# Linear-attention weights with two denominators: another order of the matmuls in a turn, three banks for the first score and one for the sum

**Trace summary.** One profiled execution on the slowest core, in us unless ns is written; L12 is line 12 of the kernel. 1 busy time (PEld: TensorE's weight loads), 2 busy tenths in 40 slices (PEclk: granted clock), 3 DMA queues, 4 the chain that ended last, 5 costly groups with the idle time before them and its releaser, 6 DMA issues. The chain is left out here.

```text
span 342.0 us, 4509 instructions; the slowest of 8 cores (335.0 to 342.0 us)
## 1 busy us (share of the span) xinstructions
PE 310.7 (91%) x1451; PEld 128.2 (37%) x1451; DVE 235.8 (69%) x536; ACT 242.5 (71%) x313; POOL 122.8 (36%) x119
## 2 busy tenths in 40 slices
PE   5696499998699999999799999999999999889995
PEld 2353112322122222232122233232443898654565
DVE  4695767763667666677886888788359678856733
ACT  2561789996689999999899989899388402611760
POOL 0141656656255567433434443434144202000000
PEclk9886589999899999999999999999999999989999
DMA  6565689583000100100000000010000000000001
GB/s 143 137 153 139 173 179 319 162 235 98 32 33 1 31 33 0 32 33 0 31 32 3 30 31 3 30 32 2 0 0 2 0 2 1 0 2 0 2 2 31
DMA packets 17786, 18.51 MB, mean 54 GB/s; under 512 B 2401, under 2 KB 14178, under 8 KB 17762
## 3 DMA queue, kind: packets, MB, share of 16 engines
q1 hardware_dynamic: 17762, 18.21, 19.7%
HBM read 13.23 MB, written 4.98 MB: 53 GB/s over the span
## 5 line engine op out<-in xcount | busy, mean ns | idle before, releaser
L687 POOL TENSOR_TENSOR r_m<-r_m,r_l 128x512 f32<-128x512 f32 x64 | 81.7, 1277 | 104.4 <-ACT r_l L827 104.4
L827 ACT ACTIVATE r_l<-r_l 128x1536 f32<-128x1536 f32 (+2 forms) x65 | 94.5, 1456 | 0.0
L850 DVE COPY r_m<-ps_second 128x512 f32<-128x512 f32 x64 | 44.2, 691 | 42.8 <-PE ps_second L714 38.6
L746 PE MATMUL ps_g<-r_m,kv 128*64 128x512 f32 x256 | 70.4, 629 | 0.0
L746 PE MATMUL ps_g<-r_l,kv 128*64 128x512 f32 x256 | 70.0, 625 | 0.0
L812 ACT ACTIVATE r_l<-ps_l 128x1024 f32<-128x1024 f32 x64 | 64.5, 1008 | 1.2 <-PE ps_l L714 1.2
L818 ACT ACTIVATE r_l<-r_l 128x512 f32<-128x512 f32 x64 | 40.3, 630 | 24.5 <-DVE r_l L858 24.4
L889 DVE TENSOR_TENSOR r_m<-r_l,ps_first 128x512 f32<-128x512 f32 x64 | 43.7, 682 | 6.1 <-ACT r_l L827 6.0
L858 DVE TENSOR_TENSOR r_l<-r_m,ps_first 128x512 f32<-128x512 f32 x64 | 43.9, 687 | 2.2
L714 PE MATMUL ps_first<-qk_st 64*128 64x512 bf16 x64 | 25.1, 392 | 13.4 <-DVE r_m L889 5.5
L714 PEld LDWEIGHTS ps_first<-qk_st 64*128 64x128 bf16 x64 | 5.9, 93 | 66.4 <-issue 65.4
(11 more groups left out here) (167 smaller groups left out, 318.0 us busy)
## 6 DMA issues: line engine op xcount, KB each, us to landing
rq_rep<-rq_scr SPq DMA_DIRECT2D x16, 256.0 KB, 3.4
qk_st<-qk_scr SPq DMA_DIRECT2D x3, 512.0 KB, 8.3
qk_scr<-parts SPq DMA_DIRECT2D x2, 672.0 KB, 4.6
qk_st<-qk_scr SPq DMA_DIRECT2D x1, 1024.0 KB, 7.6
qk_st<-qk_scr SPq DMA_DIRECT2D x6, 128.0 KB, 2.3
qk_st<-qk_scr SPq DMA_DIRECT2D x3, 256.0 KB, 4.4
qk_scr<-parts SPq DMA_DIRECT2D x2, 384.0 KB, 9.4
qk_scr<-parts SPq DMA_DIRECT2D x3, 224.0 KB, 4.9
```

The costliest lines, as they stand in the source:

```text
L687: nc.gpsimd.tensor_tensor(r, r, product[:, k % L_SLOTS, :], ALU.mult).then_inc(first_inverted, 1)
L746: last = nc.tensor.matmul(ps_g[a * KV:(a + 1) * KV, n % 2, :], kv[:, hp, a, j, :], r[:, a, :], start=j == 0, stop=j == SEQ_TILES - 1)
L827: nc.scalar.activation(r, r, ACT.Exp, scale=-1.0).then_inc(inverted, 1)
L850: nc.vector.tensor_copy(r_m[:, k % M_SLOTS, 0, :], ps_second[:]).then_inc(second_copied, 1)
```

**Timings so far.**

| what | number |
|---|---|
| time, median of 3 runs | 343.1 us |
| profiled execution, its own time | 343.75 us |
| its span (slowest core) | 342.0 us, cores 335.0 to 342.0 |
| busy: PE / ACT / DVE / POOL | 310.7 / 242.5 / 235.8 / 122.8 us |
| PE busy, 120 to 140 us | 20.00 of 20.00 us, granted clock 1.00 |
| ACT busy, 120 to 140 us | 19.01 of 20.00 us |
| PE busy and clock, 80 to 100 us | 16.16 of 20.00 us, clock 0.91 |
| a turn without a projection (58.88 to 61.69, ACT L818) | 2.81 us, ACT without idle time |
| a turn with one projection tile (135 to 138 us) | 3.08 us |
| a turn with two projection tiles (211 to 215 us) | 3.30 us |
| the loop, first ACT L818 to last ACT L827 | 43.60 to 240.86 us |

**Computes.**

```python
q = jax.nn.elu(q) + 1                      # 4 x 16 heads x 1024 tokens x 8
k = jax.nn.elu(k) + 1
rot_q = apply_rope(q)
rot_k = apply_rope(k)
attn_num = jnp.einsum('bhid,bhjd->bhij', rot_q, rot_k)
attn_denom = jnp.einsum('bhid,bhjd->bhij', q, k)
out = jnp.einsum('bhij,bhjd->bhid', attn_num / attn_denom, v)
return out.transpose(0, 2, 1, 3).reshape(B, N, D) @ w_out + b_out
```

**Patch.** The uses of a turn now stand together, then the scores l and m, then the projection. `ps_first` has three banks in place of two, with the scores still made two turns ahead; `ps_g` has one in place of two, so a round's first use waits for the rotation of the round before. VectorE does the rotation one turn earlier, ahead of the second reciprocal, and its copy of the second score straight after that reciprocal, ahead of the turn's other work. On the DMA queue the loads of `rq_rep` for rounds 2 and 3 come ahead of the later layers' weights, and that for round 4 after six of these.

```diff
+WEIGHTS_FIRST = 6
-ROTATE_TURN, PROJECT_TURN = 2, 3
-
-M_BANKS = 2
+ROTATE_TURN, PROJECT_TURN = 1, 3
+
+M_BANKS, M_AHEAD = 3, 2
-        ps_g = ctx.enter_context(nc.psum_tensor("ps_g", [P, 2, BLK], F32))
+        ps_g = ctx.enter_context(nc.psum_tensor("ps_g", [P, BLK], F32))
@@ sync
-            for dst, src in weight_loads:
+            for n in range(2, 4):
+                load_rq(n)
+            for dst, src in weight_loads[:WEIGHTS_FIRST]:
+                sp.dma_start(dst, src).then_inc(f.loaded, 16)
+            load_rq(4)
+            for dst, src in weight_loads[WEIGHTS_FIRST:]:
                 sp.dma_start(dst, src).then_inc(f.loaded, 16)
             stacks.wait_written(sp, 2, 1)
-            for n in range(2, ROUNDS):
+            for n in range(5, ROUNDS):
                 load_rq(n)
@@ tensor: use
-                    if n >= 2:
-
-                        pe.wait_ge(gq_ready, n - 1)
+                    if n >= 1:
+
+                        pe.wait_ge(gq_ready, n)
                 for a in range(2):
-                    last = nc.tensor.matmul(ps_g[a * KV:(a + 1) * KV, n % 2, :], kv[:, hp, a, j, :], r[:, a, :],
+                    last = nc.tensor.matmul(ps_g[a * KV:(a + 1) * KV, :], kv[:, hp, a, j, :], r[:, a, :],
@@ tensor: the turns
-            for k in range(-M_BANKS, len(TURNS) + LAG):
+            for k in range(-M_AHEAD, len(TURNS) + LAG):
 
                 if k >= LAG:
                     use_m(k - LAG)
+                    use_l(k - LAG)
                 if -1 <= k < len(TURNS) - 1:
                     l_score(k + 1)
-                if k >= LAG:
-                    use_l(k - LAG)
-                if k + M_BANKS < len(TURNS):
-                    m_score(k + M_BANKS)
+                if k + M_AHEAD < len(TURNS):
+                    m_score(k + M_AHEAD)
@@ vector
                 if k + 1 < len(TURNS):
                     multiply(k + 1)
 
+                n, i = TURNS[k]
+                if i == ROTATE_TURN and n >= 1:
+                    rotate(n - 1)
+
                 dve.wait_ge(inverted, k + 1)
                 nc.vector.tensor_tensor(r_m[:, k % M_SLOTS, 1, :], product[:, k % L_SLOTS, :],
                                         ps_first[:, k % M_BANKS, :], ALU.mult).then_inc(second_inverted, 1)
-                n, i = TURNS[k]
-                if i == ROTATE_TURN and n >= 1:
-                    rotate(n - 1)
+                if k + 2 < len(TURNS):
+                    copy_second(k + 2)
...
-                if k + 2 < len(TURNS):
-                    copy_second(k + 2)
```

More of the change, by code:

```diff
@@ L867, in rotate @@
                     dve.wait_ge(projected, n - GQ_SLOTS + 1)
-                nc.vector.tensor_tensor(gq[:, n % GQ_SLOTS, :], ps_g[:, n % 2, :], rq_rep[:, n % 2, :],
+                nc.vector.tensor_tensor(gq[:, n % GQ_SLOTS, :], ps_g[:], rq_rep[:, n % 2, :],
                                         ALU.mult).then_inc(gq_ready, 1)
```

**Outcome.** Faster: a run takes 5.0% less time than it did.

The kernel after takes 324.91 us (median of 4 runs, 323.75 to 327.14) against 343.1 us before; the ratio is 0.950, with a 95% interval of 0.944 to 0.956. The profiled execution took 324.39 us, and its cores spanned 317.8 to 322.6 us. The forecast was 329 us, range 324.5 to 337.

A forecast was written before the change was run, and what follows sets the result against it. The attention loop of 64 turns was taken to bound the time. From 343.1 us, savings of 5.6 (stall) + 5.7 + 2.9 + 1 = about 15 us, less 1 us for new waits, gave 329 us, range 324.5 to 337.

The forecast's parts named there:

- The stall of the rotation behind the weights: Attention loop, round 2: the rotation waits 4.92 us for rq_rep queued behind the weights; loading it earlier saves 5.6 us.
- TensorE's order: Turns with one projection tile: fewer switches between kinds of matmul save 0.21 us in each of about 27, 5.7 us.
- Turns with two tiles: Turns with two projection tiles: the new matmul order cuts each from 3.31 to 3.07 us, 12 x 0.24 = 2.9 us.
- The third bank: Turns with the layer norm: first score no longer waits for the second reciprocal; with the earlier copy, maybe 1 us saved.
- New waits for the single sum bank: Each round's first use waits for the rotation (0.69 us) while TensorE has about 1 us of work; costs 1 us.
- The rival: Late rotation holds TensorE some 1.5 us in 15 rounds, switches no cheaper: about 360 us; slower by over 2%, chance 0.04.
- The three terms of the turns: Savings in the attention loop: one-tile turns 5.7 us, two-tile turns 2.9 us, third bank with earlier copy 1 us.

**Why the prediction was right, and where its terms were off.**

The main cause is that a turn of the attention loop became shorter, from 3.08 to 2.80 us with one projection tile, and from 3.20 to 2.93 on average over the last fifteen, most of which have two; and that took several parts of the change together. TensorE was full and set the turn. The new order, in which equal kinds of matmul stand together, cut TensorE's own turn to 2.82 us; the third bank for the first score kept it from waiting for the second reciprocal at that pace. Neither pays alone: with the moved loads and the new order but two banks the kernel took 343.1 us, against 338.9 us with the moved loads only; with three banks, one sum bank and VectorE's new order but TensorE's old order it took 343.4 us; with all of them, 324.9 us. Where the rotation stands counts too: behind the second reciprocal the kernel took 334.5 us. Whether the earlier copy of the second score was needed was not tried. The moved loads of `rq_rep` removed a stall besides.

**The stall of the rotation behind the weights, counted as 5.6 us: right in cause, too large in the time.** On the slowest cores three turns fell from 14.7 to 9.2 us once `rq_rep`, the rotated queries, was loaded ahead of the weights. With that alone the kernel took 338.9 us, 3.3 less than the 342.2 us that the kernel before took beside it: some cores had not been hit, and the start of another then set the end. Part of the 5.5 us goes with the clock: TensorE stood 3.84 us, and the granted clock was then 0.68 of full from 88 to 92 us and 0.89 from 92 to 96; the first two groups of four uses took 1.66 and 1.88 us there in place of 1.08. The Trainium skill says in "DMA: Bandwidth & Descriptors", section "Queues, rings and completion order", that each DMA engine consumes the descriptors of one ring in order; the trace is in keeping with it, since the load issued behind 18 weight loads held the rotation for 4.92 us, and issued ahead of them held nothing. But most of the delay lay ahead of the rings: the load was issued only at 77.33 us, 14.6 us after the first weight load, and the slowest load of `rq_rep` took 8.5 us to land, against a median of 3.4. What part of these 8.5 us comes from the order within a ring and what from engines shared with other transfers, no run here separates.

**TensorE's order, counted as 0.21 us in about 27 turns: the cause right, the size low.** I had read a change of kind as 0.18 us, from one projection tile against four, and said that the new order removes two of them. That makes 0.36 us, yet I counted 0.2 to 0.25, without a reason, and so a turn of 2.87 us; that this came near is partly luck. The starts give less for each change (use to use 0.91 us, use to score 1.02 and 0.96; score to score 0.23, score to use 0.32), 0.26 us for the two changes that went, and so 2.82 us. With the projection put between the two scores, same matmuls and same waits, the turn was 2.93 us: 0.11 us for one change more. ScalarE's pace, not TensorE's, then set most turns, at 2.80. Turns 6 to 39, without the stall, fell from 101.2 to 92.8 us (from one ScalarE log of the product to another), 8.4 where I had 5.7. The Trainium skill has this rule in "TensorEngine Tiling (Array Packing)", section "Key Properties": a change of the tiling mode, not of the tile, drains TensorE. The trace agrees as far as it goes: scores use 64 rows, uses 64 columns and projections all of the array, and each change shows in the starts; but that it is the mode, and not bf16 against f32, no run here separates.

**Turns with two tiles, counted as 2.9 us: low.** Turns 48 to 63 fell by 4.1 us. TensorE's own turn with two tiles is 3.05 us, near the 3.07 forecast, but ScalarE keeps its 2.80 us for most of them while TensorE falls behind, and pays in a few (the turn from 204.34 to 208.00 us is 3.66 long), and some have no projection; the average is 2.93.

**The third bank, counted as part of 1 us: the step that missed.** I treated it as a small help in the turns with the layer norm. It is a condition of the rest: with two banks in the otherwise unchanged new kernel the time was 356.0 us, 31 us more, and TensorE stood 18.0 us before the first score for the second reciprocal. Before the change this wait was small (5.5 us in all in the profile): in the turn below the reciprocal ended at 150.91 us and the first score began at 151.55, since TensorE still had a use to do. Timeline of the kernel before:

```profile
150.23 0.68 DVE L889 TENSOR_TENSOR r_m<-r_l,ps_first 128x512 f32<-128x512 f32 x1
...
150.54 1.08 PE L746 MATMUL ps_g<-r_l,kv 128*64 128x512 f32 x4
...
151.55 0.39 PE L714 MATMUL ps_first<-qk_st 64*128 64x512 bf16 x1
```

The new order takes that use out from between, so with two banks TensorE stands before the score, with the next uses and score l behind it: the kernel before with only the moved loads and the new order had turns of 3.44 and 2.86 us in place of 3.08. The third bank was paid for with the second sum bank: attention a holds eight banks of 512 f32 columns before (two for score l, one for the second score, two for the first, two for the sum, one for the projection) and eight after. In the turns with the layer norm (39 to 48) the gain was 2.6 us in place of 1. With TensorE's old order in the new kernel these turns took 26.8 us for the 29.0 of before, so 2.2 of the 2.6 us need no new order; what part of them belongs to the bank and what to the earlier copy wasn't tried.

**New waits for the single sum bank, taken off with 1 us: small, as said, and already inside the turns above.** TensorE waited for the rotation four times in the loop, 2.4 us in all. It depends on where the rotation stands: put behind the second reciprocal it held TensorE 0.45 us every round, and the kernel took 334.5 us. The rival, in which the single sum bank holds TensorE 1.5 us in each of 15 rounds and the order gains nothing, for 360 us, didn't come; the nearest thing to it, the new kernel with two banks for the first score, took 356.0 us through another wait, that for the second reciprocal.

**One figure was misread.** The prediction and the table say that ScalarE's part of the loop starts at 43.60 us. That is the fourth turn; the first starts at 35.81. Nothing in the sum used it.

**The sum.** The three terms of the turns were low by 2.7, 1.6 and 1.2 us, the stall was high by 2.3, and the 1 us taken off need not have been. With these set right the terms make 18.4 us, for the 18.2 us between the two measured medians. As the start varies by more than 1 us between cores, and the kernel before itself had medians of 341.7 to 343.1 us, so close a match is partly luck. That the total came within the range is in part luck too: terms that were low stood against one that was high.

**What to carry to other kernels.**

When two limits of a loop are nearly equal, list both, with the buffer whose release each needs, before pricing a change to one: here the order of the matmuls and the third bank were each worth nothing or less without the other, and 14 us with both and VectorE's new order (338.9 to 324.9 us). Group matmuls of one shape and type, and measure the gain from start to start, since the recorded durations overlap and hardly change. With a single buffer between two engines, place the instruction that frees it ahead of any wait on a third engine; here the other place cost 9.6 us.

**What the runs showed of the hardware that was not expected.**

ScalarE's recorded durations grow while it has no idle time, and the starts keep their spacing. In the kernel after, the log of the product is recorded with 0.62 us at 53.67 us and 0.84 at 143.17, with starts 2.80 us apart throughout; after a real wait of TensorE's score it falls back. Timeline of the kernel after:

```profile
53.67 0.62 ACT L825 ACTIVATE r_l<-r_l 128x512 f32<-128x512 f32 x1
...
143.17 0.84 ACT L825 ACTIVATE r_l<-r_l 128x512 f32<-128x512 f32 x1
144.16 1.02 ACT L819 ACTIVATE r_l<-ps_l 128x1024 f32<-128x1024 f32 x1
...
146.45 0.62 ACT L825 ACTIVATE r_l<-r_l 128x512 f32<-128x512 f32 x1
```

So the group's mean of 685 ns, against 630 before, doesn't mean a slower pace, and an engine without idle time is best read from start to start. What makes the records grow wasn't tested.

The start of the loop differs by core: turns 3 to 6 took 9.1 to 9.3 us on six cores of the kernel after and 11.7 on the slowest, where the first score waited 1.8 us for `qk_st` and TensorE's uses then ran long (1.93 us for the four at 48.87 us, which usually take 1.03). The granted clock differs with it: from 48 to 52 us it was 0.57 of full on that core, and 1.00 on core 0, whose turns 3 to 6 took 9.1 us. The spread is in every kernel of this study, from 8.4 to 14.4 us, and goes into the intervals.
